# A DLRM interaction tower on one core: tile 0's small fields by 0/1 matrices, t tiles read from `hidden`, layer 0 in six shifted products and a 64-row rest

## The chip, the cores and the metric

The kernel runs on 1 core of one Trainium2 chip. The metric is device microseconds of one execution.

## The reference

2048 samples pick one row of 16 numbers from each of 39 tables. Two "interaction" layers multiply every field with every other, number by number, and sum the products with weights; their outputs, summed over the 16 numbers, and 16 dense features go through three small dense layers.

```python
e = jnp.stack([tbl_0[ids[:, 0]], ..., tbl_38[ids[:, 38]]], axis=1)      # (2048, 39, 16)
def _cin_layer(h, h0, W, b):
    z = jnp.einsum('bhd,bmd->bhmd', h, h0)
    z = z.reshape(z.shape[0], -1, z.shape[-1])
    y = jnp.einsum('oc,bcd->bod', W, z) + b[None, :, None]
    return jax.nn.relu(y)
y0 = _cin_layer(x, x, W0, b0)                       # 128 outputs from 39 * 39 products
next_hidden, direct0 = (y0[:, :64, :], y0[:, 64:, :])
direct1 = _cin_layer(next_hidden, x, W1, b1)        # 128 outputs from 64 * 39 products
z = jnp.sum(jnp.concatenate([direct0, direct1], axis=1), axis=-1)
h = jnp.concatenate([z, dense_ctx], axis=1)
h = jnp.maximum(h @ W_top1 + b_top1, 0.0)
h = jnp.maximum(h @ W_top2 + b_top2, 0.0)
y = h @ W_top3
```

The tables of 19 fields have only 1000 or 1250 rows, the others 12500 or 125000.

## The kernel before, in words

**Tiles.** The samples are cut into 16 tiles of 128. For a tile, GpSimd gathers 39 fields with one indirect DMA each (L418) into `emb`, TensorE transposes the 624 columns (L441, five pieces), ScalarE copies them from PSUM to `x_stage` (L621, L623), and SyncE writes them to DRAM (`x_rows`, L340 to L342). There the row of a field holds its 16 numbers for 128 samples, 2048 values, so a half tile is 8 numbers x 128 samples = 1024 columns.

**Layer 0 of a half.** `x_tiles` has five loads of 117 rows (L352, 468 KB each): three copies of the 39 fields, each copy shifted by another number (`SHIFT_BASE_STEP`). Multiplying two of the five tiles gives 117 pair products in each column. `UNITS0` names seven such pairs of tiles: one alone (a form of 117x1024 on VectorE, L778), and two groups of three, formed bank by bank (four forms of 117x1536). TensorE multiplies them with `w0_sb` into `ps_0` (L449): 7 pairs x 2 banks of 512 columns = 14 products per half. Each such product of whole float32 numbers is two records in the trace.

**Layer 1 of a half.** ScalarE evacuates the 64 hidden outputs to `hidden` (L657). SyncE waits for that, writes `hidden` to DRAM (`y_rows`, L366), waits for the landing and reads it back as four `t_tiles` (L372): row 8u + v of tile j holds hidden row 4u + j, each of 16 rows eight times. Five `s_tiles` (L361) hold the x rows in the other order. `UNITS1` has 20 pairs of an s and a t tile, formed by L778 in 16 granules; half of them are split: ScalarE rounds them to a high part (L637), VectorE subtracts (L817, `low_ring`), and TensorE makes three passes of high and low parts (L459). The others are whole (L449, 20 products). L673 evacuates `ps_1`, L855 and L862 sum over the 16 numbers.

**What sets the order.** Each engine has its own queue of instructions in the order of the program, with waits on semaphores in between. VectorE: layer 0 of a half, layer 1 of the other, in turn. SyncE's order for tile i is `write_x(i+1)`, `load_x(i+1, 0)`, `write_y(i, 1)`, `load_t(i, 1)`, `load_s(i, 1)`, `load_x(i+1, 1)`, `write_y(i+1, 0)`, `load_t(i+1, 0)`, `load_s(i+1, 0)`. x, s and t tiles of a half have one buffer, except t with two; a load waits for the forms that read the old contents. Formed products go through a ring of six slots, `unit_ring`.

**The start and the end.** SyncE loads ids and nine constants; VectorE waits for the latter (L883, L885). Then comes tile 0's gather, and every stage follows it without overlap. After the last tile, `head1`, `head2` and `head3` are the dense layers; in `head3` (L594) products with one output column each are put at output rows 0, 32, 64 and 96.

Of the kernel before, what the change touches and what calls it, by code (L numbers as in the profile page):

```python
# [32 lines left out]
F32 = mybir.dt.float32  # L33
# [6 lines left out]
P = 128  # L40
# [15 lines left out]
XROWS = max(b + s * (GROUPS - 1) for b, s in SHIFT_BASE_STEP) + F  # L56

# [12 lines left out]
UNITS0 = [[(0, 2)], [(0, 3), (1, 3), (2, 3)], [(0, 4), (1, 4), (2, 4)]]  # L70
# [103 lines left out]
def interaction_kernel(nc, *, dense_t, ids, tables, w0_plain, b0, w1_plain, w1_split, b1,  # L174
                       wt1, bt1, wt2, bt2, wt3, ident, out):
    with ExitStack() as ctx:
# [11 lines left out]
        y_dram = nc.dram_tensor("y_rows", [TILES, HALVES, H1, COLS], F32, kind="Internal").ap()  # L188
# [7 lines left out]
        x_tiles = head_tiles[0:P0]  # L196
        s_tiles = sb("s_tiles", [P, RX, COLS])
# [8 lines left out]
        w0_sb = sb("w0_sb", [P0, len(PLAIN0), OUT])  # L206
# [41 lines left out]

        head_banks = [acc[:, q * BANK:(q + 1) * BANK]
# [6 lines left out]
        gather_begun = sem("gather_begun")  # L256
        transpose_begun = sem("transpose_begun")
# [44 lines left out]
        CONSTS_LANDED = 16 * len(consts)  # L302

# [20 lines left out]
        @block.sync
        def _(sp):
            sp.dma_start(ids_ring[:, 0, :], ids[0]).then_inc(first_ids_in, 16)
            for dst, src in consts:
# [15 lines left out]

            def load_x(i, h, last_use=None):
# [675 lines left out]
```

## Time and profile before

| | |
|---|---|
| median of 3 runs | 1536.09 us (1534.59 to 1536.12) |
| the profiled execution | 1536.87 us, its span 1534.9 us |
| TensorE busy | 1445.9 us (94%) |
| VectorE busy | 1409.7 us (92%) |
| ScalarE busy | 546.1 us (36%) |
| GpSimd busy | 1035.8 us (67%) |
| moved by DMA | 254.53 MB |

The time of an execution is that of the whole launch; the span goes from the first to the last instruction of the program. Busy time is the union of an engine's records; TensorE's records are longer than the distance between their starts, so its share says little on how much room it has. All times below are from the span's start, in us unless marked ns.

### The profile page before, as it was taken

Reading aid. Unit: us, or ns where it says so; the run is one execution under the profiler, and the core shown is the slowest. Engines: PE = TensorE matmul, PEld = TensorE weight load, DVE = VectorE, ACT = ScalarE, POOL = GpSimd, SP = SyncE. Lnnn points to the kernel's source line nnn. Section 1 sums busy time; section 2 is a strip of 40 time slices with the busy share of each in tenths; the row PEclk is TensorE's granted clock in tenths of the full one; section 3 lists DMA queues with packets and bytes.
Section 4 is the critical chain, followed back from the end, with each engine's and each line's share of the span. In section 5 each row is a group of like instructions: output and inputs, shape, how many; then the busy total and the mean of one; then the engine's idle time right before and its main releaser. Section 6 shows DMA issues by size and latency. Waiting matters only on the chain.

```text
span 1534.9 us, 14836 instructions
## 1 busy us (share of the span) xinstructions
PE 1445.9 (94%) x4384; PEld 818.7 (53%) x4384; DVE 1409.7 (92%) x1006; ACT 546.1 (36%) x452; POOL 1035.8 (67%) x643
## 2 busy tenths in 40 slices
PE   0189999999999999999999999999999999999999
PEld 0035555555555555555555555555555555555557
DVE  1068999999999999999999999999999999999972
ACT  0022434334333343334233343333233333343346
POOL 7788888888888886798888888885988860000000
PEclk9989999999999999999999999999999999999999
DMA  2478877777777877667768877676667776564500
GB/s 68 107 182 208 196 184 183 184 176 181 184 169 185 195 184 180 176 172 178 183 171 193 191 185 185 157 185 189 173 171 197 183 182 187 161 178 117 151 0 1
DMA packets 105999, 254.53 MB, mean 166 GB/s; under 512 B 19169, under 2 KB 47697, under 8 KB 105962
## 3 DMA queue, kind: packets, MB, share of 16 engines
q1 hardware_dynamic: 85530, 248.83, 62.6%
q0 software_dynamic: 20448, 5.45, 4.5%
q8 instruction: 10, 0.16, 0.0%
q14 instruction: 11, 0.09, 0.0%
HBM read 236.50 MB, written 17.70 MB: 166 GB/s over the span
## 4 chain that ended last, share of the span: by engine, by line
DVE 44%; PE 26%; issue 20%; DMA 5%; POOL 2%; DVEq 1%; SPq 1%; ACT 0%; POOLq 0%; ACTq 0%
DVE unit_ring L778 31%; PE ps L449 16%; DVE low_ring L817 11%; PE ps L459 7%; DMA s_tiles<-x_rows 3%; POOL emb L418 2%; DVE feat_a L862 2%; DMA x_tiles<-x_rows 2%; DVE direct_sums L855 1%; DMA y_rows<-hidden 1%; PE ps L557 0%; PE ps L559 0%; PE ps L558 0%; DVEq L796 0%; PE ps_x L559 0%
## 5 line engine op out<-in xcount | busy, mean ns | idle before, releaser
L418 POOL DMA_INDIRECT emb<-in_tbl,ids_ring x624 | 1026.6, 1645 | 190.1 <-issue 190.1
L449 PE MATMUL ps<-unit_ring,w_sb 128*128 128x512 f32 (+1 forms) x2176 | 986.4, 597 | 27.4 <-DVE unit_ring L778 25.2
L778 DVE TENSOR_TENSOR unit_ring<-s_tiles,t_tiles 128x1024 f32<-128x1024 f32 (+1 forms) x512 | 740.2, 1489 | 0.9 <-DMA s_tiles<-x_rows 0.2
L449 PEld LDWEIGHTS ps<-unit_ring,w_sb 128*128 128x128 f32 (+1 forms) x2176 | 411.7, 191 | 457.6 <-issue 413.2
L637 ACT ACTIVATE high_ring<-unit_ring 128x1536 fp32r<-128x1536 f32 (+1 forms) x256 | 323.8, 1271 | 554.0 <-DVE unit_ring L778 549.3
L817 DVE TENSOR_TENSOR low_ring<-unit_ring,high_ring 128x1536 fp32r<-128x1536 f32 (+1 forms) x256 | 381.4, 1490 | 6.3 <-ACT high_ring L637 6.3
L459 PE MATMUL ps<-high_ring,w_high 128*128 128x512 f32 x640 | 353.7, 553 | 3.6 <-DVE low_ring L817 3.6
L778 DVE TENSOR_TENSOR unit_ring<-x_tiles 117x1536 f32<-117x1536 f32 (+1 forms) x160 | 253.0, 1650 | 70.3 <-DMA x_tiles<-x_rows 70.3
L459 PE MATMUL ps<-low_ring,w_high 128*128 128x512 f32 x640 | 251.9, 394 | 0.0
L459 PE MATMUL ps<-high_ring,w_low 128*128 128x512 f32 x640 | 249.2, 389 | 0.0
L459 PEld LDWEIGHTS ps<-high_ring,w_high 128*128 128x128 f32 x640 | 120.6, 188 | 82.1 <-issue 57.2
L459 PEld LDWEIGHTS ps<-high_ring,w_low 128*128 128x128 f32 x640 | 120.8, 189 | 77.3 <-issue 60.3
L673 ACT ACTIVATE direct<-ps,b_sb 128x1024 f32<-128x1024 f32 x32 | 66.4, 2075 | 216.0 <-PE ps L459 213.6
L459 PEld LDWEIGHTS ps<-low_ring,w_high 128*128 128x128 f32 x640 | 120.0, 187 | 28.3
L657 ACT ACTIVATE hidden<-ps,b_sb 64x1024 f32<-64x1024 f32 x32 | 35.5, 1109 | 135.7 <-PE ps L449 135.7
L661 ACT ACTIVATE direct<-ps,b_sb 64x1024 f32<-64x1024 f32 x32 | 71.5, 2233 | 0.8
L441 PE MATMUL ps_x<-ident_sb,emb 128*128 128x128 f32 (+1 forms) x80 | 11.9, 282 | 54.2 <-DMA emb<-in_tbl,ids_ring 54.2
L862 DVE TENSOR_REDUCE feat_a<-direct 128x2048 f32 (+1 forms) x16 | 36.6, 2285 | 4.9 <-ACT direct L673 4.9
L441 PEld LDWEIGHTS ps_x<-ident_sb,emb 128*128 128x128 f32 (+1 forms) x80 | 9.9, 143 | 56.1 <-issue 54.1
L431 POOL DMA_DIRECT2D ids_ring<-in_ids x15 | 9.0, 601 | 33.7 <-PE ps_x L441 31.2
L914 DVE TENSOR_TENSOR low_ring<-unit_ring,high_ring 128x512 fp32r<-128x512 f32 x16 | 10.8, 690 | 21.4 <-ACT high_ring L741 21.4
L621 ACT ACTIVATE x_stage<-ps_x 128x512 f32<-128x512 f32 x16 | 10.1, 631 | 46.6 <-PE ps_x L441 46.6
(39 smaller groups left out, 196.8 us busy)
## 6 DMA issues: line engine op xcount, KB each, us to landing
s_tiles<-x_rows SPq DMA_DIRECT2D x160, 512.0 KB, 9.8
x_tiles<-x_rows SPq DMA_DIRECT2D x160, 468.0 KB
t_tiles<-y_rows SPq DMA_DIRECT2D x128, 512.0 KB, 8.1
emb<-in_tbl,ids_ring POOLq DMA_INDIRECT x624
x_rows<-x_stage SPq DMA_DIRECT2D x32, 256.0 KB, 2.4
y_rows<-hidden SPq DMA_DIRECT2D x32, 256.0 KB, 6.7
x_tiles<-in_wt SPq DMA_DIRECT2D x2, 512.0 KB, 7.5
x_rows<-x_stage SPq DMA_DIRECT2D x16, 56.0 KB, 2.0
```

The costliest lines, as they stand in the source:

```text
L418: nc.gpsimd.indirect_dma_start(out=emb[i % EMBS][:, f * D:(f + 1) * D], out_offset=None, in_=tables[f], in_offset=bass.IndirectOffsetOnAxi ...
L441: last = nc.tensor.transpose(ps_x[0:lines, t * P:(t + 1) * P], rows[:, t * P:t * P + lines], ident_sb[:])
L449: mm = nc.tensor.matmul(acc[:, q * BANK:(q + 1) * BANK], weights[:, order.index(pair), :], unit_ring[0:rows, slot, n * len(banks) + at, :] ...
L459: mm = nc.tensor.matmul(acc[:, q * BANK:(q + 1) * BANK], weights[:, order.index(pair), :], ring[:, at + n, :], start=False, stop=(last and ...
L637: nc.scalar.activation(high_ring[:, at, :], unit_ring[:, (turn.units + formed - 1) % NUNIT, 0:len(unit), :], ACT.Copy).then_inc(highs_form ...
L657: nc.scalar.activation(hidden[:], ps_0[0:H1, :], ACT.Relu, bias=b0_sb[0:H1]).then_inc(hidden_ready, 1)
L661: nc.scalar.activation(direct0[h * H1:(h + 1) * H1, :].rearrange("p (b d) -> p d b", d=DH), ps_0[H1:P, :].rearrange("p (d b) -> p d b", d=DH),
L673: nc.scalar.activation(direct1[:].rearrange("p h c -> p (h c)").rearrange("p (b d) -> p d b", d=D)[:, h * DH:(h + 1) * DH, :], ps_1[:].rea ...
L778: nc.vector.tensor_tensor(out[:, 0:len(unit) * len(banks), :], operand(left, [a for a, _ in unit]), operand(right, [b for _, b in unit]), ...
L817: nc.vector.tensor_tensor(low_ring[0:rows, at, :], whole.pop(0), high_ring[0:rows, at, :].bitcast(F32), ALU.subtract).then_inc(lows_formed, 1)
L855: nc.vector.tensor_reduce(direct0_sums[:], direct0[:].rearrange("p (b d) -> p b d", d=DH), AX_X, ALU.add).then_inc(sums0, 1)
L862: nc.vector.tensor_reduce(feat_a[:, bass.ds(i * P, P)], direct1[:].rearrange("p h c -> p (h c)").rearrange("p (b d) -> p b d", d=D), AX_X, ...
```

## The change

It has three parts. Fields are put in another order (`field_order`: the 16 small ones last), with the weights' columns to match.

1. **Tile 0's 16 small fields.** GpSimd gathers 23 fields for tile 0 in place of 39 (`POOLED`). The other 16 are made by TensorE: their tables lie in `t_tiles` (125 rows, 8 or 10 table rows on each), the ids are copied to all 125 rows, VectorE compares them with row numbers (L1087; the numbers lie in PSUM) to 0/1 matrices, and TensorE multiplies tables and matrices (L580), four fields side by side at output rows 0, 32, 64 and 96. ScalarE copies the results (L794), SyncE writes them to `x_rows` (L440). ScalarE also starts the tables' load and turns the ids into float32.
2. **t tiles from SBUF.** `y_rows` is gone. A t tile is loaded from `hidden` itself; ScalarE's evacuation to `hidden` waits for the four t loads of the half before, in place of the write of y.
3. **Layer 0.** The shifts are chosen so that two groups of three pairs give nearly all products. Seven spare rows (117 to 123) of three x tiles and a rest of 64 rows give the others. The rest has its own tile, `left_tiles`: two operands of 512 columns, bank 0 of the half on rows 0 to 63 and bank 1 on rows 64 to 127, four loads. VectorE forms it with one product of 128x512, and TensorE multiplies rows 0 to 63 into bank 0 and rows 64 to 127 into bank 1. An x write repeats 3 pieces in place of 4.

```diff
-SHIFT_BASE_STEP = [(9, 1), (24, 1), (18, 2), (24, 3), (4, 3)]
+SHIFT_BASE_STEP = [(0, 1), (3, 1), (6, 1), (0, 0), (17, 0)]
 NX = len(SHIFT_BASE_STEP)
-X_ORDER = (0, 2, 1, 3, 4)
+X_ORDER = (3, 0, 1, 2, 4)
...
+LEFT = (NX, NX)
+LEFT_SHIFTS = (18, 19)
+LEFT_ROWS = 32
+SPARE = F - LEFT_ROWS
+SPARE_FROM = {0: LEFT_ROWS, 3: (LEFT_ROWS + LEFT_SHIFTS[0]) % F, 4: (LEFT_ROWS + LEFT_SHIFTS[1]) % F}
...
-UNITS0 = [[(0, 2)], [(0, 3), (1, 3), (2, 3)], [(0, 4), (1, 4), (2, 4)]]
+UNITS0 = [[LEFT], [(0, 3), (1, 3), (2, 3)], [(0, 4), (1, 4), (2, 4)]]
...
+def left_view(i, h, side, q):
+    rows = x_dram[i]
+    shift, apart = ((0, 0), (LEFT_SHIFTS[0], LEFT_SHIFTS[1] - LEFT_SHIFTS[0]))[side]
+    return bass.AP(rows.tensor, rows.offset + shift * (D * P) + h * COLS + q * BANK,
+                   [[D * P, LEFT_ROWS], [apart * D * P, len(LEFT_SHIFTS)], [1, BANK]])
...
-        def t_view(i, h, j):
-            rows = y_dram[i, h]
-            return bass.AP(rows.tensor, rows.offset + j * COLS, [[RY * COLS, UY], [0, VX], [1, COLS]])
+        def t_view(j):
+            return hidden[j:H1:RY, :].unsqueeze(1).broadcast_to([UY, VX, COLS])
...
             def load_x(i, h, last_use=None):
...
                 sp.wait_ge(x_written, written)
+                for side, q, view in lefts:
+                    sp.dma_start(left_tiles[q * HALF:(q + 1) * HALF, side, :], view).then_inc(left_loaded, 16)
                 for j in X_ORDER:
                     sp.dma_start(x_tiles[:, j, :], views[j]).then_inc(x_loaded[j], 16)
+                    if j in SPARE_FROM:
+                        sp.dma_start(head_tiles[P0:ROWS0, j, :], spares[j]).then_inc(x_loaded[j], 16)
...
-            def write_y(i, h):
-                to = y_dram[i, h]
+            def load_t(i, h):
                 sp.wait_ge(hidden_ready, 2 * i + h + 1)
-                sp.dma_start(to, hidden[:]).then_inc(y_written[h], 16)
...
+            def take_hot():
+                pe.wait_ge(hot_tables_in, 16)
+                for m, chunks in enumerate(HOT_CHUNKS):
+                    pe.wait_ge(hot_formed, SIDE * (m + 1))
...
+                    for c in range(chunks):
+                        for g in range(SIDE):
+                            mm = nc.tensor.matmul(out[g * 32:g * 32 + D, :], part[:, g, c, :], one_hot[m][:, g, c, :],
+                                                  start=(c == 0), stop=(c == chunks - 1))
+                    mm.then_inc(hot_taken, 1)
+
+            def left_part(acc, slot, first):
+                weights = w0_sb[:, PLAIN0.index(LEFT), :]
+                for q in range(NBANK):
+                    rows = slice(q * HALF, (q + 1) * HALF)
+                    mm = nc.tensor.matmul(acc[:, q * BANK:(q + 1) * BANK], weights[rows], unit_ring[rows, slot, 0, :],
+                                          start=first, stop=False)
+                mm.then_inc(plains_used, 1)
...
             def evacuate0(i, turn, tile, h):
-                if not (isinstance(tile, int) and tile == 0):
-                    if h == 0:
-                        act.wait_ge(y_written[1], tile * 16)
-                    else:
-                        act.wait_ge(y_written[0], (tile + 1) * 16)
-                elif h == 1:
-                    act.wait_ge(y_written[0], 16)
+                for j in range(RY):
+                    if h == 1:
+                        act.wait_ge(t_loaded[0][j], (tile + 1) * 16)
+                    elif not (isinstance(tile, int) and tile == 0):
+                        act.wait_ge(t_loaded[1][j], tile * 16)
...
+            for m, chunks in enumerate(HOT_CHUNKS):
...
+                dve.wait_ge(hot_numbers_ready, m // HOT_BATCH + 1)
+                if m == 3:
+                    dve.wait_ge(hot_taken, 1)
+                for g in range(SIDE):
...
+                    nc.vector.tensor_tensor(one_hot[m][:, g, :, :], number.broadcast_to([HOT_ROWS, chunks, P]),
+                                            counts.unsqueeze(2).broadcast_to([HOT_ROWS, chunks, P]),
+                                            ALU.is_equal).then_inc(hot_formed, 1)
```

**Where instructions move.** VectorE from the program's start to the end of tile 0's layer 0, before (a row is a line, an operation, output<-inputs, the output's shape and a count):

```order
L881 MEMSET feat_b 64x2048
L883 TENSOR_TENSOR w_sb<-unit_ring 117x896
L885 TENSOR_TENSOR w_low<-direct,w_high 128x1280
L778 TENSOR_TENSOR unit_ring<-x_tiles 117x1024
L778 TENSOR_TENSOR unit_ring<-x_tiles 117x1536 x4
L778 TENSOR_TENSOR unit_ring<-x_tiles 117x1024
L778 TENSOR_TENSOR unit_ring<-x_tiles 117x1536 x4
```

and now:

```order
L1076 MEMSET feat_b 64x2048
L1087 TENSOR_TENSOR s_tiles<-t_tiles,ps 125x1024 x4
L1087 TENSOR_TENSOR x_tiles<-t_tiles,ps 125x1024 x4
L1087 TENSOR_TENSOR unit_ring<-t_tiles,ps 125x1024 x4
L1087 TENSOR_TENSOR s_tiles<-t_tiles,ps 125x1280 x4
L1091 TENSOR_TENSOR w_sb<-unit_ring 128x896
L1093 TENSOR_TENSOR w_low<-direct,w_high 128x1280
L953 TENSOR_TENSOR unit_ring<-left_tiles 128x512
L967 TENSOR_TENSOR unit_ring<-x_tiles 124x1536 x4
```

Sixteen comparisons stand ahead of the weights' sums, and the form of 117x1024 is one of 128x512, in every half.

TensorE from its start into tile 0's layer 0, now; before, it began with its five transposes (L441) and 14 products per half from there:

```order
L580 MATMUL ps<-s_tiles,t_tiles 16x128 x32
L580 MATMUL ps<-x_tiles,t_tiles 16x128 x32
L580 MATMUL ps<-unit_ring,t_tiles 16x128 x32
L580 MATMUL ps<-s_tiles,t_tiles 16x128 x40
L566 MATMUL ps_x<-ident_sb,emb 128x128 x2
L566 MATMUL ps_x<-ident_sb,emb 112x128
L588 MATMUL ps<-unit_ring,w_sb 128x512 x2
L600 MATMUL ps<-unit_ring,w_sb 128x512 x12
```

The 136 products of the small fields stand ahead of three transposes, and each half has two 64-row products (L588) and twelve whole ones.

SyncE from the second load of x in tile 0 on, before:

```order
L352 DMA x_tiles<-x_rows 117x1x1024 x5
L366 DMA y_rows<-hidden 64x1024
L372 DMA t_tiles<-y_rows 128x1x1024 x4
L366 DMA y_rows<-hidden 64x1024
L372 DMA t_tiles<-y_rows 128x1x1024 x4
```

and now:

```order
L473 DMA left_tiles<-x_rows 64x1x512 x4
L475 DMA x_tiles<-x_rows 117x1x1024
L477 DMA x_tiles<-x_rows 7x1024
L475 DMA x_tiles<-x_rows 117x1x1024
L477 DMA x_tiles<-x_rows 7x1024
L475 DMA x_tiles<-x_rows 117x1x1024 x3
L477 DMA x_tiles<-x_rows 7x1024
L491 DMA t_tiles<-hidden 128x1x1024 x8
```

A load of x is twelve DMAs in place of five, and the two writes of y are gone from between it and the t loads.

## Rows read from the trace of the kernel before

**Rows 1.** The windows: PE, PEld, DVE, ACT, POOL busy us (x), PEclk, DMA share, GB/s.
```profile
200.00:300.00 100.00, 99.87 (x301) 56.10 (x300) 99.94 (x70) 38.21 (x29) 83.23 (x57) 1.00 0.75 186
```

**Rows 2.** The timeline of VectorE, 698 to 788 us: start, duration, line, form, count.
```profile
698.66 3.50 DVE L778 TENSOR_TENSOR unit_ring<-s_tiles,t_tiles 128x1024 f32<-128x1024 f32 x3
...
785.35 3.49 DVE L778 TENSOR_TENSOR unit_ring<-s_tiles,t_tiles 128x1024 f32<-128x1024 f32 x3
```

**Rows 3.** The timeline of TensorE, 698 to 788 us.
```profile
709.60 0.71 PE L441 MATMUL ps_x<-ident_sb,emb 128*128 128x128 f32 x5
710.15 14.76 PE L449 MATMUL ps<-unit_ring,w_sb 117*128 117x512 f32 x34
...
746.71 0.40 PE L459 MATMUL ps<-low_ring,w_high 128*128 128x512 f32 x1
746.99 1.98 PE L449 MATMUL ps<-unit_ring,w_sb 128*128 128x512 f32 x4
```

**Rows 4.** The timeline of all engines, 0 to 60 us.
```profile
14.07 1.09 DVE L883 TENSOR_TENSOR w_sb<-unit_ring 117x896 f32<-117x896 f32 x1 [11.06 <-DMA bt_sb<-in_bt]
...
51.69 0.94 POOL L418 DMA_INDIRECT emb<-in_tbl,ids_ring  x1 [0.31 <-issue]
...
54.17 1.30 PE L441 MATMUL ps_x<-ident_sb,emb 128*128 128x128 f32 x5 [54.17 <-DMA emb<-in_tbl,ids_ring]
...
59.88 0.99 SPq L352 DMA_DIRECT2D x_tiles<-x_rows  x1
```

**Rows 5.** The timeline of VectorE, 52 to 125 us; in brackets the idle time before.
```profile
68.54 1.28 DVE L778 TENSOR_TENSOR unit_ring<-x_tiles 117x1024 f32<-117x1024 f32 x1 [51.67 <-DMA x_tiles<-x_rows]
75.00 6.76 DVE L778 TENSOR_TENSOR unit_ring<-x_tiles 117x1536 f32<-117x1536 f32 x4 [5.19 <-DMA x_tiles<-x_rows]
92.22 1.23 DVE L778 TENSOR_TENSOR unit_ring<-x_tiles 117x1024 f32<-117x1024 f32 x1 [10.45 <-DMA x_tiles<-x_rows]
96.46 6.77 DVE L778 TENSOR_TENSOR unit_ring<-x_tiles 117x1536 f32<-117x1536 f32 x4 [3.02 <-DMA x_tiles<-x_rows]
```

**Rows 6.** Groups of instructions by form: busy us, mean ns | idle before.
```profile
L778 DVE TENSOR_TENSOR unit_ring<-s_tiles,t_tiles 128x1024 f32<-128x1024 f32 x256 | 301.8, 1222 | 0.5
...
L778 DVE TENSOR_TENSOR unit_ring<-x_tiles 117x1024 f32<-117x1024 f32 x32 | 39.2, 1225 | 62.1 <-DMA x_tiles<-x_rows 62.1
...
L914 DVE TENSOR_TENSOR low_ring<-unit_ring,high_ring 128x512 fp32r<-128x512 f32 x16 | 10.8, 690 | 21.4 <-ACT high_ring L741 21.4
...
L920 DVE COPY direct<-ps 128x512 f32<-128x512 f32 x1 | 0.7, 692 | 6.0 <-PE ps L594 6.0
```

**Rows 7.** The timeline of TensorE, 1525 to 1535 us.
```profile
1528.64 0.39 PE L558 MATMUL ps<-high_ring,w_low 128*128 128x512 f32 x1
1528.86 0.39 PE L559 MATMUL ps<-low_ring,w_high 128*128 128x512 f32 x1
1529.18 2.73 PE L594 MATMUL ps<-unit_ring,wt_sb 128*1 128x512 f32 x16
```

**Rows 8.** The windows of L594 alone: PE and PEld, records open in each (x).
```profile
1529.20:1529.60 0.40, 0.40 (x3) 0.08 (x6) 1.00 0.00 0
1529.60:1529.70 0.10, 0.10 (x6) 0.00 (x0) 1.00 0.00 0
```

**Rows 9.** The chain of waits in order of time: start, duration, what.
```profile
57.31 2.56 DMA x_rows<-x_stage
...
550.31 8.24 DMA y_rows<-hidden
563.13 14.15 DMA s_tiles<-x_rows
584.70 3.48 DVE unit_ring L778 x3
```

**Rows 10.** The timeline of SyncE, 700 to 760 us.
```profile
716.83 5.23 SPq L352 DMA_DIRECT2D x_tiles<-x_rows  x5
...
731.58 2.82 SPq L372 DMA_DIRECT2D t_tiles<-y_rows  x4
```

More of the change, by code:

```diff
@@ L64, with field_order @@
 X_WRITES = 3
+ROWS_OF = {1000: (125, 8), 1250: (125, 10)}
+HOT_ROWS = 125
+HOT = (1000, 1000, 1000, 1250)
+SIDE = 4
+POOLED = F - SIDE * len(HOT)
+FIRST_PIECES = -(-POOLED * D // P)
+FIRST_LAST = POOLED * D - (FIRST_PIECES - 1) * P
+HOT_AGAIN = max(0, -(-(XROWS - F - POOLED) // SIDE))
+HOT_CHUNKS = [ROWS_OF[v][1] for v in HOT]
+HOT_TABLE_AT = [sum(SIDE * c * D for c in HOT_CHUNKS[:m]) for m in range(len(HOT))]
+HOT_TABLES = sum(SIDE * c * D for c in HOT_CHUNKS)
+HOT_COUNTS = sorted(set(HOT_CHUNKS))
+HOT_COUNT_AT = {c: sum(HOT_COUNTS[:n]) for n, c in enumerate(HOT_COUNTS)}
+HOT_FIELDS = SIDE * len(HOT)
+HOT_BATCH = 2
+POOLED_AGAIN = min(XROWS - F, POOLED) * D
+assert all(v == rows * c for v, (rows, c) in ROWS_OF.items()) and len(HOT) == 2 * HOT_BATCH
+def field_order(sizes):
+    hot = []
+    for v in HOT:
+        hot += [f for f in range(F) if sizes[f] == v and f not in hot][:SIDE]
+    return [f for f in range(F) if f not in hot] + hot
 RY, RX, UY, VX = 4, 5, 16, 8
[L70 removed]
+UNITS0 = [[LEFT], [(0, 3), (1, 3), (2, 3)], [(0, 4), (1, 4), (2, 4)]]
 UNITS1 = [[(0, j), (1, j), (2, j)] for j in range(RY)] + [[(3, j), (4, j)] for j in range(RY)]
@@ L247, in interaction_kernel @@
         ps_1 = ps("ps_1", [P, COLS])
+        hot_count_ps = ps_1[0:HOT_ROWS, 0:sum(HOT_COUNTS)]
+        hot_ps = [ps_0[:, n * BANK:n * BANK + HOT_BATCH * P] for n in range(2)]
         head_banks = [acc[:, q * BANK:(q + 1) * BANK]
@@ L446, in plain @@
                 unit, banks, _ = granule
+                if unit == [LEFT]:
+                    assert not last
+                    left_part(acc, slot, first)
+                    return
                 for n, pair in enumerate(unit):
                     for at, q in enumerate(banks):
-                        mm = nc.tensor.matmul(acc[:, q * BANK:(q + 1) * BANK], weights[:, order.index(pair), :],
+                        mm = nc.tensor.matmul(acc[:, q * BANK:(q + 1) * BANK], weights[0:rows, order.index(pair), :],
@@ L984 @@
     a = {name: np.asarray(x) for name, x in inputs.items()}
+    order = field_order([a[f"tbl_{f}"].shape[0] for f in range(F)])
+    hot = order[POOLED:]
+    a["L0_rec_W0"] = a["L0_rec_W0"].reshape(OUT, F, F)[:, order][:, :, order].reshape(OUT, F * F)
+    a["L0_rec_W1"] = a["L0_rec_W1"].reshape(OUT, H1, F)[:, :, order].reshape(OUT, H1 * F)
     forward, backward = layer0_rows()
@@ L1007 @@
     }
-    arrays |= {f"tbl_{f}": a[f"tbl_{f}"] for f in range(F)}
+    arrays |= {f"tbl_{f}": a[f"tbl_{f}"] for f in order}
     arrays = {f"in_{name}": np.ascontiguousarray(x) for name, x in arrays.items()}
```

206 lines of the change are left out of this document (166 added, 40 removed).

## The prediction

> **What bounds the kernel now.** I read the busy time by windows first: in 100 us of the middle TensorE is busy for 99.87, VectorE for 99.94, GpSimd for 83.23 [rows 1]. Two engines are at the limit, and a busy TensorE proves little because its records overlap. So I went to the timeline of single instructions for one tile. On VectorE the same form begins at 698.66 and again at 785.35 [rows 2], a period of 86.69 us for a tile (two halves), and in between nearly every product starts where the one before ended. On TensorE the period is the same, with small holes. Its 34 whole records take 14.76 at 0.59 each, so they start (14.76 - 0.59) / 33 = 0.43 apart; four should take 1.88, and those at 746.99 take 1.98; the record ahead of them began at 746.71 and its follower was due 0.23 later, at 746.94 [rows 3]. That is about 0.15 us of waiting in a tile. **VectorE is the bound; TensorE has some 0.15 us to spare in 86.7.** Other engines are off the path: GpSimd's gathers end well before the span does, and in the steady tiles no wait for a transfer shows.
>
> The second place is the start. The first tile's 39 gathers follow one another at 0.94 + 0.31 = 1.25 us, the last at 51.69; TensorE does nothing before its transposes at 54.17, and the rows of x are in DRAM when SP issues the first load at 59.88 [rows 4]. VectorE waits 51.67, 5.19, 10.45 and 3.02 us, all for x loads, and its work goes on without such waits from 96.46 + 6.77 = 103.2 [rows 5].
>
> **Part 1: layer 0's small product, on VectorE.** Per half tile the form over 117x1024 becomes one over 128x512; the four forms of 1536 elements stay (124 rows in place of 117; rows are lanes: 117 and 128 of them take 1225 and 1222 ns for 1024 elements). From 1225 ns the form goes to the 690 of a 128x512 product [rows 6]: 0.535 us less. In the start the gain lies beside waits; in the other 30 of 32 half tiles it is on the bound: 30 x 0.535 = **16.0 us less**. VectorE's tile becomes 85.6 us.
>
> **Part 2: the same product, on TensorE.** Fourteen products per half become twelve plus a pair of 64-row ones on the two halves of the array. One 128x512 product is two records, 2 x 0.43 = 0.86 us [rows 3]. If the pair runs side by side it costs 0.86, and TensorE saves 0.86 per half, 1.72 in a tile. This case has such products once, in the head: L594's run on four strips of columns. Its 16 records would take 16 x 0.43 = 6.9 us end to end, and took 2.73 [rows 7], waits included; three are open up to 1529.6 and six just after, so three first passes ran together and then their second passes [rows 8]. I take side by side. A change into that mode costs 0.09 us: L559 begins at 1528.86, 0.22 after the one before it, the next would be due at 1529.09, and L594 begins at 1529.18 [rows 7]. Two such changes per half are 0.36 in a tile. TensorE's tile: 86.69 - 0.15 - 1.72 + 0.36 = 85.2, still under VectorE's 85.6, so part 1 is kept whole. The bounds: no overlap gives 86.54 + 0.36 = 86.9, TensorE then sets the pace; full overlap gives 85.2. The nearest row is L594's, though it splits columns and not rows, so I take its value.
> Against it stands a rule of the Trainium skill (TensorE: Matmul & The Clock Gate, "What overlaps and what doesn't"): matmuls start and end in program order. By that rule, of a pair A and B, A's second pass would start before B's first, three slots of 0.43 and not two, and the sum would come to 1518; rows 8 speak against it.
>
> **Part 3: the start.** Tile 0 gathers 23 fields, 16 fewer: 16 x 1.25 = 20 us, the last one at about 31.7, transposes possible at 34. Whether the hot path is as early:
> - Transfers: 2.2 MB of constants held VectorE up to 14.07 [rows 4]: issued from 1.2 on, 170 GB/s. Ids spread to 125 rows (1.0 MB) and tables (1.1 MB) come first, on two queues: about 12.5 us. The constants then land at about 24, behind VectorE's new work.
> - VectorE: twelve comparisons of 125x1024 and four of 125x1280, one operand in PSUM. A copy of 512 from PSUM (L920) takes 692 ns and a product from SBUF 690 (L914) [rows 6], so I take SBUF's pace: at 1.14 and 1.40 between starts 12 x 1.14 + 4 x 1.40 = 19.3, from 13.5 to 32.8.
> - TensorE follows each group of four; after the last, ten rounds of four strips. The first five transposes take 1.30, some 0.22 from start to start with 0.42 for one [rows 4]; two passes of 128 columns are 0.43, ten rounds 4.4: end at 37.2. This, not the gather, now ends last; the gathers' 3 us of slack pays if they slow.
> - Transposes 1.1 (three pieces in place of five), staging 1.5 + 0.7, four and four issues on SP at 0.5, and 2.56 to land [rows 9]: the rows are in DRAM at about 44.8. Before: 59.9. **15 us earlier.**
> - Each load_x carries 0.61 MB more (four left tiles, three spare ones) ahead of what the second form waits for: at 186 GB/s [rows 1] up to 3.3 us, less what lies behind it; I take 2.6, paid twice before 103 us, since both loads are waited for [rows 5]: 15 - 5.2 = 9.8. That the t loads no longer wait for a write of y (8.24 us once [rows 9]) is worth nothing here: I find x last in both kernels. Tile 1's x load was just in time; I take 1 us of new stall there, between 0 and 2.3. In all the start gives **9 us**; ends: 13 if the added loads hide, 3 if the gathers slow beside the comparisons as they do in the steady state (57 POOL instructions in 100 us [rows 1], 1.8 each) and the hot tables land 4 us late.
>
> **Part 4: t from `hidden`, loads otherwise.** Gone per half: a 256 KB write, its landing, SP's wait. Added: `hidden` is now held until the four t loads land, so ScalarE's next evacuation (L657) waits for them, and behind it on ScalarE the high parts and with them L817. t is issued at about 725, behind the loads of x, in place of 731.58 [rows 10] and the next evacuation is due a half period of 43 us after the last: hidden by some 20 us, cost nothing. The s loads behind t on the queue are the tight ones: one issued at 563.13 lands 14.15 later, at 577.3, and the layer 1 form that needs it starts at 584.70 [rows 9], 7.4 us of slack. Net traffic is 0.61 - 0.26 - 0.03 = 0.32 MB more per half, 1.7 us: 5.7 left. SP's twelve issues for one load_x, about 8 us in place of 5.23 [rows 10], lie before `hidden` is ready or just past it. Cost nothing. GpSimd and the head are untouched.
>
> **Sum.** The profiled execution took 1536.87 (span 1534.9): 1536.87 - 16.0 - 9 = 1511.9. The median shown is 0.8 lower, so **1511 us**.
>
> **Rivals.**
> 1. *The pair overlaps by half or not at all.* Half (three slots of 0.43): TensorE's tile is 86.06, the steady gain is 15 x 0.63 = 9.4: 1518. None: 86.9, 15 x 0.2 lost: 1530. For it: no row shows row strips. Against: rows 7 and 8. Chances 0.10 and 0.06.
> 2. *The hot products of tile 0 run one by one.* 136 products of two passes: at the 0.11 us of steady transposes (0.71 for five [rows 3]) 30 us and some for the slow first ones: they end near 51, not 37, the start loses 14 and the time is 1525. Chance 0.08. With the gathers and tables late in part 3 instead: 1517, in the forecast's own range.
> 3. *Slower: t loads from SBUF are late.* A 512 KB load takes 2.8 us at 186 GB/s. From `hidden` each reads only 16 rows, each eight times. If the four took 5.7 us more than their 11.3, the s loads behind them come late for the odd half, and from there every us costs 15. At half pace it is 11.3 - 5.7 = 5.6 x 15 = 84: 1595. For it: y's write from the same rows took 8.24 [rows 9]; against: that one stood behind x loads. Chance 0.05. The Trainium skill (SBUF — State Buffer, "Door 1: The DMA port swizzle") says that partitions 0 to 63 reach 8 of 16 ports, some 218 GB/s. That ceiling lies above the 186 seen in rows 1, by an estimate from that page 2.4 us a load; so it gives no stall here, but little room.
> 4. *The change does less than it says:* VectorE's saved 0.535 us turns into waiting for high parts or for tile slots. Then only the start is left, 1527. No row shows VectorE waiting in the steady state. Chance 0.04.
>
> **The numbers.** Forecast (1503 to 1518) 0.67; rivals 0.10, 0.06, 0.08, 0.05, 0.04. Leaving out the slow t loads and the no-overlap case, and a little below, the range is 1503 to 1526. A difference of 0.2% (3 us) is about what can be told from none. Faster: all but rival 3 and some of what is unnamed, 0.91; same 0.03; slower 0.06.
>
> **What would show it.** Right: VectorE's period near 85.6 us per tile with no idle; the two 64-row products' records in pairs a few ns apart, two slots in all; the first x load issued near 45 us and steady work from about 94. Wrong: a VectorE idle time ended by TensorE in every tile (rival 1 or 4); hot products 0.2 us apart one after another (2); idle before forms ended by s or t loads (3); comparisons well over 1.2 us each, or a first x load after 50 us.

## The result: faster, by less than half of the forecast

The changed kernel takes 1528.9 us, the median of 6 runs (1525.98 to 1532.42), beside 1536.11 of the kernel before on the same chip (1534.4 to 1537.1): a ratio of 0.9948, 95% interval 0.9937 to 0.996. The forecast was 1511 (1503 to 1526), so the time lies above the range. The profiled execution took 1525.98, its span is 1524.2 us: 10.7 less than before's 1534.9. It is the fastest of the six, and the medians lie only 7.2 apart.

**The steady state came as forecast.** First VectorE by time in the changed kernel, the same form in two tiles, then the small product's group by lines, from 300 to 1300 us:

```profile
604.23 3.50 DVE L967 TENSOR_TENSOR unit_ring<-s_tiles,t_tiles 128x1024 f32<-128x1024 f32 x3
...
689.84 3.50 DVE L967 TENSOR_TENSOR unit_ring<-s_tiles,t_tiles 128x1024 f32<-128x1024 f32 x3
```

```profile
L953 DVE TENSOR_TENSOR unit_ring<-left_tiles 128x512 f32<-128x512 f32 x23 | 15.7, 681 | 0.0
```

The period is 689.84 - 604.23 = 85.61 us (before 86.69 [rows 2]), the small product takes 681 ns where 690 were forecast, and nothing waits in front of it.

**TensorE has no time to spare any more.** Its timeline at the pair of 64-row products (L588), and the same stretch cut in windows, of that line alone (records in brackets):

```profile
707.98 0.71 PE L557 MATMUL ps_x<-ident_sb,emb 128*128 128x128 f32 x5
708.62 1.13 PE L588 MATMUL ps<-unit_ring,w_sb 64*128 64x512 f32 x4
709.68 0.70 PE L600 MATMUL ps<-unit_ring,w_sb 124*128 124x512 f32 x1
```

```profile
708.60:708.64 0.04, 0.02 (x2) 0.03 (x2) 1.00 0.50 102
708.64:709.14 0.50, 0.50 (x2) 0.28 (x4) 1.00 0.42 69
709.14:709.18 0.04, 0.04 (x4) 0.00 (x0) 1.00 0.12 13
```

A window counts the records that touch it: the first holds the two first passes, the last their ends and the two second passes. So the halves of the array do run side by side, as taken. But the second pair comes 0.53 us behind the first and not 0.43, and the follower starts at 709.68, 1.06 after the pair began where 0.86 was in the sum. Getting into the mode costs 0.10 beside this (0.09 in the sum). The next pair comes 0.33 behind the record before it, and such records are 0.23 apart:

```profile
750.62 0.39 PE L610 MATMUL ps<-high_ring,w_low 128*128 128x512 f32 x1
750.84 0.40 PE L610 MATMUL ps<-low_ring,w_high 128*128 128x512 f32 x1
751.17 1.13 PE L588 MATMUL ps<-unit_ring,w_sb 64*128 64x512 f32 x4
```

**The start came out later, not earlier.** VectorE from the hot part's comparisons to the last wait for x, to be read against [rows 5]:

```profile
26.86 4.61 DVE L1087 TENSOR_TENSOR s_tiles<-t_tiles,ps 125x1024 f32<-125x1024 f32 x4 [23.86 <-ACT t_tiles L786]
...
63.10 0.69 DVE L953 TENSOR_TENSOR unit_ring<-left_tiles 128x512 f32<-128x512 f32 x1 [14.58 <-DMA left_tiles<-x_rows]
73.50 6.76 DVE L967 TENSOR_TENSOR unit_ring<-x_tiles 124x1536 f32<-124x1536 f32 x4 [9.71 <-DMA x_tiles<-x_rows]
89.35 0.69 DVE L953 TENSOR_TENSOR unit_ring<-left_tiles 128x512 f32<-128x512 f32 x1 [9.09 <-DMA left_tiles<-x_rows]
100.77 6.79 DVE L967 TENSOR_TENSOR unit_ring<-x_tiles 124x1536 f32<-124x1536 f32 x4 [10.72 <-DMA x_tiles<-x_rows]
```

The comparisons start at 26.86 and not at 13.5, and the last four forms of x at 100.77 where before they started at 96.46 [rows 5]. What VectorE waited for was ScalarE's conversion of the hot numbers, and that waited for their transfer. ScalarE by time, and the piece that the chain of waits gives to that transfer:

```profile
0.83 0.56 ACTq L780 DMA_DIRECT2D t_tiles<-in_hot_tables  x1
...
17.05 0.19 ACT L782 ACTIVATE ps<-t_tiles 125x18 f32<-125x18 f32 x1 [14.34 <-DMA t_tiles<-in_hot_counts]
25.70 2.00 ACT L786 ACTIVATE t_tiles<-t_tiles 125x1024 f32<-125x1024 int32 x2 [8.46 <-DMA t_tiles<-in_hot_ids]
```

```profile
1.67 24.00 DMA t_tiles<-in_hot_ids
```

Issued at 1.67, landed at 25.67; forecast about 12.5. The queue table for 3 to 13 us shows why that is odd (q10 carries ScalarE's transfer, the hot tables, q1 those of SyncE, the numbers among them; the columns are packets, MB and the share of 16 DMA engines):

```profile
q1 hardware_dynamic: 509, 1.22, 55.9%
q10 hardware_dynamic: 96, 0.84, 30.5%
```

The tables' queue kept 0.305 x 16 = 4.9 engines busy, though it had packets waiting all the while: the load has 125 of them, and 96 passed in these 10 us.

**The bookkeeping.** I split each span where the last four forms of x of tile 0 begin. Before: 96.46, and 1438.4 behind it. After: 100.77, and 1423.4. (The expectations count from the forms of layer 1, 6.7 us further on.) So the work behind that point gave 15.0, and the start took 4.3. The forecast was 16.0 and 9, but its 9 holds 1 us of new stall that lies behind this point; put there, it is 15.0 behind and 9.8 won before. The stall came as 1.42 us of waiting for an s tile:

```profile
155.71 5.09 DVE L967 TENSOR_TENSOR unit_ring<-s_tiles,t_tiles 128x1536 f32<-128x1536 f32 x3 [1.42 <-DMA s_tiles<-x_rows]
```

### The profile page after: what moved, and what is told of

It reads as the page before. It is cut to its first block, busy times and chain, and to the rows that moved or that the text cites. A ratio compares the mean times of both kernels' runs of the same rounds, so it can differ in the third digit from the quotient of the medians.

```text
span 1524.2 us, 15747 instructions
## 1 busy us (share of the span) xinstructions
PE 1437.5 (94%) x4654; PEld 812.5 (53%) x4654; DVE 1411.5 (93%) x1022; ACT 551.3 (36%) x463; POOL 999.7 (66%) x627
## 4 chain that ended last, share of the span: by engine, by line
PE 84%; DVE 8%; DMA 4%; SPq 2%; issue 2%; ACT 0%; DVEq 0%; ACTq 0%
PE ps L600 52%; PE ps L610 26%; DVE unit_ring L967 4%; PE ps L588 2%; DVE low_ring L1009 2%; DMA t_tiles<-in_hot_ids 2%; DMA x_tiles<-x_rows 2%; DMA s_tiles<-x_rows 1%; DVE s_tiles L1087 1%; SPq L475 1%; PE ps_x L557 1%; PE ps L709 0%; PE ps L711 0%; PE ps L710 0%; SPq L473 0%
## 5 line engine op out<-in xcount | busy, mean ns | idle before, releaser
L534 POOL DMA_INDIRECT emb<-in_tbl,ids_ring x608 | 990.5, 1629 | 185.3 <-issue 185.3
L600 PE MATMUL ps<-unit_ring,w_sb 128*128 128x512 f32 (+1 forms) x2048 | 927.7, 596 | 25.7 <-DVE unit_ring L967 23.5
L600 PEld LDWEIGHTS ps<-unit_ring,w_sb 128*128 128x128 f32 (+1 forms) x2048 | 385.7, 190 | 441.1 <-issue 371.0
L967 DVE TENSOR_TENSOR unit_ring<-x_tiles 124x1536 f32<-124x1536 f32 x128 | 216.2, 1748 | 20.4 <-DMA x_tiles<-x_rows 20.4
L588 PE MATMUL ps<-unit_ring,w_sb 64*128 64x512 f32 x128 | 37.1, 656 | 15.8 <-DVE unit_ring L953 12.5
L953 DVE TENSOR_TENSOR unit_ring<-left_tiles 128x512 f32<-128x512 f32 x32 | 21.8, 682 | 23.7 <-DMA left_tiles<-x_rows 23.7
L580 PE MATMUL ps<-s_tiles,t_tiles 125*16 125x128 f32 x144 | 7.7, 407 | 34.2 <-DVE s_tiles L1087 34.2
L1087 DVE TENSOR_TENSOR s_tiles<-t_tiles,ps 125x1024 f32<-125x1024 f32 (+1 forms) x8 | 10.3, 1345 | 23.9 <-ACT t_tiles L786 23.9
```

The costliest lines, as they stand in the source:

```text
L534: nc.gpsimd.indirect_dma_start(out=emb[i % EMBS][:, f * D:(f + 1) * D], out_offset=None, in_=tables[f], in_offset=bass.IndirectOffsetOnAxi ...
L588: mm = nc.tensor.matmul(acc[:, q * BANK:(q + 1) * BANK], weights[rows], unit_ring[rows, slot, 0, :], start=first, stop=False)
L600: mm = nc.tensor.matmul(acc[:, q * BANK:(q + 1) * BANK], weights[0:rows, order.index(pair), :], unit_ring[0:rows, slot, n * len(banks) + a ...
L967: nc.vector.tensor_tensor(out[:, 0:len(unit) * len(banks), :], operand(left, [a for a, _ in unit]), operand(right, [b for _, b in unit]), ...
L1087: nc.vector.tensor_tensor(one_hot[m][:, g, :, :], number.broadcast_to([HOT_ROWS, chunks, P]), counts.unsqueeze(2).broadcast_to([HOT_ROWS, ...
```

## The experiments

Theory (**row count**): a transfer over 125 partitions is dealt to 5 of the 16 DMA engines, so the hot numbers queue behind the hot tables on the same five. Rivals: the **order** (tables ahead of numbers) or the **bytes** of the start. For the rest: TensorE's true bound, what layer 0's loads cost at the start, what t costs. Each time is a median, with the kernel before on the same chip beside it.

### The changed kernel again

> The changed kernel itself, unaltered. Its six times spread over 6.4 us (1525.98 to 1532.42) where the kernel before spread over 2.7. Theory: TensorE and VectorE both need 85.6 us a tile now, so small differences in transfers are no longer taken up by slack; the median again lies in 1526 to 1531 and its spread is over 4 us, with the steady period at 85.6 to 85.7. Rival: the first six were a chance, and the spread is under 3 us like before's.

1527.06 us (1523.09 to 1532.4), before 1537.51: 0.993 (0.991 to 0.995). The spread was there again. In this profile (span 1527.5) the last four forms of x begin at 104.26, and behind that point lie 1423.2 us, 0.2 from the first one:

```profile
104.26 6.76 DVE L967 TENSOR_TENSOR unit_ring<-x_tiles 124x1536 f32<-124x1536 f32 x4 [10.92 <-DMA x_tiles<-x_rows]
```

So two executions of one kernel differ by 3.5 us in the start, where VectorE waits for transfers, and by 3.3 in the span. The idea that lost slack in the steady state causes the spread falls: the period is 85.61 in both.

### Cut the hot loads at row 112

```diff
+HOT_PARTS = ((0, 112), (112, 125))
-sp.dma_start(hot_ids_sb, bass.AP(hot_ids.tensor, hot_ids.offset, [[0, HOT_ROWS], [1, HOT_FIELDS * P]]))\
-    .then_inc(hot_ids_in, 16)
+for lo, hi in HOT_PARTS:
+    sp.dma_start(hot_ids_sb[lo:hi], bass.AP(hot_ids.tensor, hot_ids.offset, [[0, hi - lo], [1, HOT_FIELDS * P]]))\
+        .then_inc(hot_ids_in, 16)
```

(the same for the counts and, on ScalarE, the tables; waits for 32)

> Only the loads of the hot numbers, tables and counts are cut in two by partitions, 0 to 111 and 112 to 124; the bytes, queues and order stay. Theory (row count): 125 rows go to few of the 16 DMA engines: the 8704-byte packets of the tables run 1.8 to 15.7 us and the 8192-byte ones of the numbers 15.3 to 25.0, about five at a time, and the numbers wait behind the tables on those engines. With 112 rows on 16 engines (and 13 on 13) both land by about 13 us, the comparisons start near 14 instead of 26.9, the first load of x is issued near 45 to 47 instead of 57.6, and the time falls by 8 to 12 us to about 1519. Rival (order): the numbers wait for the tables because these are ahead in the queue, however the rows are dealt; then the split moves their landing by under 3 us and the time by under 2. Rival (bytes): the bytes of the start as a whole need till 25; also no change.

1515.71 us (1514.14 to 1520.57): 0.9865 (0.9848 to 0.9883), 11.4 less than the changed kernel: within the 8 to 12 expected, though the time named with them was 1519. The tables' queue from 3 to 6 us, the numbers in the chain of waits, and VectorE:

```profile
q10 hardware_dynamic: 119, 0.85, 96.7%
```

```profile
2.83 10.07 DMA t_tiles<-in_hot_ids
```

```profile
14.09 4.61 DVE L1091 TENSOR_TENSOR s_tiles<-t_tiles,ps 125x1024 f32<-125x1024 f32 x4 [11.08 <-ACT t_tiles L790]
...
27.67 5.67 DVE L1091 TENSOR_TENSOR s_tiles<-t_tiles,ps 125x1280 f32<-125x1280 f32 x4
...
89.62 6.76 DVE L971 TENSOR_TENSOR unit_ring<-x_tiles 124x1536 f32<-124x1536 f32 x4 [10.66 <-DMA x_tiles<-x_rows]
```

and of TensorE and SyncE the last group of hot products and the first load of x:

```profile
33.39 4.01 PE L583 MATMUL ps<-s_tiles,t_tiles 125*16 125x128 f32 x80 [3.65 <-DVE s_tiles L1091]
```

```profile
44.05 2.59 SPq L476 DMA_DIRECT2D left_tiles<-x_rows  x4
```

Now the tables' queue keeps 0.967 x 16 = 15.5 engines busy with the same 125 rows, the numbers land at 12.9 and the comparisons start at 14.09. "Order" and "bytes" as the whole cause are refuted: neither was changed.

### Tables behind the numbers; and both edits

```diff
 sp.dma_start(hot_ids_sb, bass.AP(hot_ids.tensor, hot_ids.offset, [[0, HOT_ROWS], [1, HOT_FIELDS * P]]))\
     .then_inc(hot_ids_in, 16)
+sp.dma_start(hot_tables_sb, hot_tables).then_inc(hot_tables_in, 16)
-act.dma_start(hot_tables_sb, hot_tables).then_inc(hot_tables_in, 16)
```

> Only the load of the hot tables is moved from ScalarE's queue to SyncE's, behind that of the hot numbers; 125 rows each as in the change. Row count theory: the numbers go over the same few engines but first: about 10 us from near 3 us on, so they land at 13 to 15; the tables take the 10 us behind them, landing at 24 to 26, when the first comparisons are done anyway. Comparisons start near 16, the first load near 48, the time is 1519 to 1521. If the bytes as a whole are the limit, the same gain. Order theory: the same gain too. So this run tells a limit of the transfers from one of ScalarE, and beside the split it tells whether the order alone is enough: the row count theory has packets of both loads still about five at a time, the rivals have more.

> Both edits: loads cut at row 112, and the tables on SyncE's queue behind the numbers. Row count theory: the numbers land at 6 to 9, the tables by 13 to 15; comparisons start near 9 to 10, the first load near 42 to 44, the time is about 1516 to 1518 (13 to 15 us of head start, less some 2 to 3 that the second loads of x and the loads of t give back). Order theory: like the order edit alone. If the gathers on GpSimd's queue (23 of them, last at about 37 in the changed kernel) set the first load in place of the hot part, it stays above 46.

1519.26 us (0.9867 to 0.9896), as expected, and 1513.12 us (0.9835 to 0.9862), 3 less than expected. The numbers' piece of the chain, in the first and in the second:

```profile
1.63 15.43 DMA t_tiles<-in_hot_ids
```

```profile
2.52 6.04 DMA t_tiles<-in_hot_ids
```

Order matters too: it alone gives 7.8 us, which fits two loads that share engines. But 125 rows first in line still need till 17.1, and cut at 112 they are there at 8.6. With both edits the gather ends last again: the hot products are done at 32.67, and the transposes begin at 35.02, behind GpSimd's last gather of tile 0.

### Cut at row 62 instead

```diff
-HOT_PARTS = ((0, 112), (112, 125))
+HOT_PARTS = ((0, 62), (62, 125))
```

> As the run that cut the hot loads at row 112, with the same number of transfers and bytes, but cut at row 62. Theory (the rows of a transfer are dealt evenly, to the largest number of engines up to 16 that divides them): 125 rows to 5, 112 to 16, but 62 to 2 and 63 to 9. On two engines 31 packets each of the tables (0.33 us) and then of the numbers take 10 us and 10 us, so the numbers land at 22 to 26 again, the comparisons start at 23 to 27 and the gain of the cut is gone: 1525 to 1529. Rival (two transfers in place of one are what helps, or 125 rows is merely slow as such): as the cut at 112, numbers at 13, 1514 to 1517.

1540.09 us (1535.97 to 1542.09), 1.0013 (1.0003 to 1.0022): slower than the uncut change and than either side expected. From 14 to 22 us the tables' queue, and the numbers in the chain:

```profile
q10 hardware_dynamic: 30, 0.24, 11.0%
```

```profile
2.25 34.57 DMA t_tiles<-in_hot_ids
```

0.110 x 16 = 1.8 engines. This decides between the theory and its rivals: the same bytes in the same number of transfers take 34.57 or 10.07 us by where the rows are cut. The size was missed: the theory had the numbers land at 22 to 26, and they landed at 36.8. SyncE's other transfers run in that time too (its queue has 64.9% from 14 to 22 us); how much of the 11 us is theirs was not taken apart. 5, 16 and 2 engines are what the Trainium skill (DMA: Bandwidth & Descriptors, "Why a DMA increments its semaphore by 16 and not by 1") says: a transfer goes to the largest number of engines up to 16 that divides the slowest dimension of both its sides (125, 112 and 62 here). The traces agree in all three, with 4.9, 15.5 and 1.8 engines of work.

### The parts by themselves

t alone is the kernel before with `load_t` reading `hidden` and no write of y. "No hot part" is the change with `range(F)` gathers and `write_x(0)` in tile 0 (and two x tiles zeroed first, beside the gathers). "Layer 0 alone" is that with t through DRAM as before.

> The kernel before with one part of the change: t tiles read from the rows' buffer in SBUF, no write of them to DRAM. Theory: nothing in the steady state (VectorE is the bound at 86.7 us a tile and the t loads have slack), and at the start the loads of t come after the second loads of x: 0 to -1 us, 1536 to 1538 beside before's 1537.5. Rival (reading 64 partitions of SBUF for 128 is slow, t late each tile): over 1545. Second rival: the DRAM round trip cost bandwidth that the start needs: -2 to -4.

> The change without its hot part: all 39 fields of tile 0 are gathered as before; layer 0 and t as in the change. Theory: the first load is issued near 60 as before, the steady work starts 50 us later at about 110 (in the changed kernel it came 49.9 and 53.2 us behind the first load, in the three runs with early numbers 49.7 to 51.7), and from there to the end it takes 1416 to 1418 in all five profiles of the changed kernel and its edits: 1526 to 1529. So the hot part as placed in the change is worth 0 to 3 us, and with its numbers on time 13. Rival (the hot part costs more elsewhere than it gives, by its traffic and the weights behind it): 1520 to 1524.

> Layer 0 of the change alone: all fields gathered, y rows through DRAM as before. Theory: -16.0 (30 half tiles of 0.535 us less) and +5 to +6 (1 MB more of left tiles and spare rows in the two loads of x at the start) and +1 (stall in tile 1): 1526 to 1529, and the same as the run without the hot part within 1.5 us, as t is worth nothing. Rival (the added transfers of layer 0 cost nothing at the start): 1521 to 1523.

Measured, with before at 1536.79: 1537.37 (0.9992 to 1.001), 1533.54 (0.9961 to 0.9983) and 1532.75 (0.9957 to 0.998). The last four forms of x in the three:

```profile
96.94 6.76 DVE L762 TENSOR_TENSOR unit_ring<-x_tiles 117x1536 f32<-117x1536 f32 x4 [3.90 <-DMA x_tiles<-x_rows]
```

```profile
108.13 6.77 DVE L957 TENSOR_TENSOR unit_ring<-x_tiles 124x1536 f32<-124x1536 f32 x4 [10.91 <-DMA x_tiles<-x_rows]
```

```profile
104.32 6.76 DVE L965 TENSOR_TENSOR unit_ring<-x_tiles 124x1536 f32<-124x1536 f32 x4 [7.82 <-DMA x_tiles<-x_rows]
```

t alone is worth nothing, as forecast. Both others missed their expectation by some 4 us. In layer 0 alone the last forms of x begin at 104.32 where before had 96.46: 7.9 us later and not 5.2, with the first load issued at 60.2 in place of 59.9. And the work behind that point takes 1427.0, 3.6 more than in the change. There the t loads, by way of DRAM, are issued only at 106.28, the s loads behind them, and VectorE waits longer for the s tile (1.42 in the change):

```profile
162.84 5.09 DVE L965 TENSOR_TENSOR unit_ring<-s_tiles,t_tiles 128x1536 f32<-128x1536 f32 x3 [3.70 <-DMA s_tiles<-x_rows]
```

Without the hot part, but with t from `hidden`, the t loads are issued right behind the second loads of x, and x is at 108.13, 3.8 later. That is one profile against one, where the changed kernel alone spreads by 3.5, and the two medians lie 0.8 apart with intervals that overlap. So that t takes transfer time from x is not shown by these runs; it is tested below.

The hot part, by the medians (1533.54 without it, 1528.9 and 1527.06 with it), is worth some 4 to 7 us as it stands, not 0 to 3.

### TensorE's bound: whole products, and a tiny form

```diff
 for q in range(NBANK):
-    rows = slice(q * HALF, (q + 1) * HALF)
-    mm = nc.tensor.matmul(acc[:, q * BANK:(q + 1) * BANK], weights[rows], unit_ring[rows, slot, 0, :],
+    mm = nc.tensor.matmul(acc[:, q * BANK:(q + 1) * BANK], weights, unit_ring[:, slot, 0, :],
```

> The change with its pair of 64-row products replaced by two products over all 128 rows (layer 0's left part is then summed with the wrong weights; every other instruction stays). Theory: side by side the two halves take 0.53 us a pass, two passes, with 0.19 to get in and out, 1.24 us a half tile; one after the other at full height they take four passes of 0.43, 1.72 us. So TensorE's tile grows from 85.6 to 86.5 to 86.6, TensorE alone sets the period, and the time is 13 to 15 us over the changed kernel's: 1540 to 1543. Rival (the halves hardly overlap, TensorE has slack anyway): within 3 us of the changed kernel, 1526 to 1531.

```diff
-nc.vector.tensor_tensor(unit_ring[:, slot, 0, :], left_tiles[:, 0, :], left_tiles[:, 1, :],
+nc.vector.tensor_tensor(unit_ring[:, slot, 0, 0:cols], left_tiles[:, 0, 0:cols], left_tiles[:, 1, 0:cols],
```

(`cols` is 2 in the loop. The first run leaves out the split into halves, the second most of the form; so both sum other numbers, and no other instruction is changed.)

> The change with the form of the left products cut from 512 to 2 columns in the loop (14 tiles; the slot keeps older products there, which is what layer 0 then sums): VectorE has 0.6 us less per half tile and TensorE the same work. Theory (TensorE is at its bound too, 85.6 us a tile with its pair): period stays 85.5 to 85.7, time within 2 us of the changed kernel, 1525 to 1530. Rival (VectorE alone is the bound, TensorE at 85.2 as forecast): the period falls to 85.2 and the time by 5 to 6 us. Second rival (TensorE has more slack than that): by up to 16 us.

1541.79 us (1.0021 to 1.0044) and 1527.81 us (0.9925 to 0.9955; the changed kernel had 1527.06 and 1528.9). The sum over `direct1`, which comes once per tile, in two neighbouring tiles, first with whole products, then with the tiny form:

```profile
651.83 2.28 DVE L1056 TENSOR_REDUCE feat_a<-direct 128x2048 f32 x1
...
738.45 2.28 DVE L1056 TENSOR_REDUCE feat_a<-direct 128x2048 f32 x1
```

```profile
645.98 2.28 DVE L1057 TENSOR_REDUCE feat_a<-direct 128x2048 f32 x1
...
731.64 2.28 DVE L1057 TENSOR_REDUCE feat_a<-direct 128x2048 f32 x1
```

With whole products the tile takes 86.62 us: the pair is worth 1.0 us a tile, some 14 us of time. With VectorE relieved of 1.1 us a tile the period stays at 85.66, and nothing is won. What VectorE no longer spends on the form it waits before the low parts, first in the changed kernel, then with the tiny form (300 to 1300 us, nearly 12 tiles):

```profile
L1009 DVE TENSOR_TENSOR low_ring<-unit_ring,high_ring 128x1024 fp32r<-128x1024 f32 (+1 forms) x188 | 278.0, 1479 | 0.0
```

```profile
L1009 DVE TENSOR_TENSOR low_ring<-unit_ring,high_ring 128x1024 fp32r<-128x1024 f32 (+1 forms) x187 | 276.9, 1481 | 9.7 <-ACT high_ring L818 9.7
```

The period follows TensorE's work and not VectorE's: TensorE is the bound at once. 85.18 (the forecast's tile) + 2 x (1.06 - 0.86) = 85.58 explains all but 0.1 of it.

### What the start still waits for

On the run with both edits:

```diff
 load_x(0, 1, C0.units)
+for j in (3, 0, 1, 2):
+    sp.wait_ge(x_loaded[j], 2 * LANDED[j])
 load_t(0, 0)
```

> On the run with both edits (split and order, 1513.1): SyncE waits until the second loads of x have landed before it issues the first loads of t. Without the hot part, t from the buffer in SBUF issued at 94.9, right behind the second loads of x, went with x landing so that its last forms started at 108.1, while with t through DRAM (loads only at 106) they started at 104.3 and the steady work 2.9 us earlier. Theory (the start is bound by transfers at 200 to 240 GB/s with the queues full, and t takes a share that x needs first): steady work 3 us earlier, 1509.5 to 1511. Rival (t is then late itself, as layer 1 needs three of its tiles at once): 0 to +4, 1513 to 1517.

1509.72 us (0.9811 to 0.9838), and when repeated:

> The base of the run beside it, repeated on the same chip: 1508 to 1511, spread 4 to 7 us. The times of its profiles and of those before it went with where steady work started, not with the 1416 to 1418 us behind that, so a fast profile again shows an early start and the same rest.

1510.86 us (0.981 to 0.9837). The last forms of x in the two profiles (spans 1503.2 and 1509.1):

```profile
80.25 6.76 DVE L973 TENSOR_TENSOR unit_ring<-x_tiles 124x1536 f32<-124x1536 f32 x4 [9.38 <-DMA x_tiles<-x_rows]
```

```profile
84.07 6.76 DVE L973 TENSOR_TENSOR unit_ring<-x_tiles 124x1536 f32<-124x1536 f32 x4 [9.44 <-DMA x_tiles<-x_rows]
```

The median falls by 2 to 3 us against 1513.12, in both trials and as the theory expected; one profile against one would not show it, as a single kernel spreads by 4 us here. So the wait is worth that; that it is x which lands earlier by it is argued, not shown. Two more edits on that base: s tiles 3 and 4 loaded behind t, and the left tiles of tile 0 issued by ScalarE.

```diff
-load_s(0, 0)
+load_s(0, 0, parts=S_FREE[:1])
...
 load_t(0, 0)
+load_s(0, 0, parts=S_FREE[1:])
```

> As the run in which t waits for x, and also the loads of s tiles 3 and 4 of half tile (0,0) moved behind those of t: layer 1 forms with s tiles 0 to 2 first, and 1 MB less stands between the first and the second loads of x. Theory (bytes): x lands up to 1 MB / 215 GB/s = 4.9 us earlier than in the run before it, steady work starts 3 to 5 us earlier: 1505 to 1508, if tiles 3 and 4 still come in time (they are formed with some 12 us after the first product of layer 1). Rival: s tiles 3 and 4 are late and stop VectorE for what was won: 1509 to 1512.

```diff
-load_x(0, 0)
+load_x(0, 0, i_left=False)
...
+act.wait_ge(x_written, 16 * X_WRITES)
+act.wait_ge(hot_written, HOT_WRITTEN)
+first_left(0)
+act.wait_ge(units_formed, C0.units)
+first_left(1)
 evacuate0(0, PROLOGUE, 0, 0)
```

> On the run in which t waits for x: the eight loads of the left tiles of tile 0 are issued by ScalarE (which waits there anyway), bytes unchanged; SyncE issues 9 transfers per load of x, not 13. Theory (issue): SyncE's first x tile is issued 2.6 us earlier in both loads, steady work starts 3 to 5 us earlier, 1505 to 1507 if the base is 1509.7. Rival (bytes at 200 to 240 GB/s set it): within 1 us of the base. Between them, with part of each load bound by either: -1 to -3.

1509.32 us (0.9805 to 0.9831) and 1509.56 us (0.9801 to 0.9828); the base gave 1509.72 and 1510.86. Neither is told from it, and neither brings the 3 to 5 us that its theory expected. The last forms of x:

```profile
82.39 6.77 DVE L974 TENSOR_TENSOR unit_ring<-x_tiles 124x1536 f32<-124x1536 f32 x4 [11.44 <-DMA x_tiles<-x_rows]
```

```profile
83.46 6.81 DVE L984 TENSOR_TENSOR unit_ring<-x_tiles 124x1536 f32<-124x1536 f32 x4 [4.84 <-DMA x_tiles<-x_rows]
```

ScalarE's issues let SyncE's first x tile go 2.6 us earlier, and x was no earlier for it: issuing is not the limit by more than about 1 us. But 1 MB less ahead of x did not bring its 3 to 5 us either, so "bytes alone" is not shown. What makes layer 0's loads cost 7.9 us at the start stays open between their bytes and how they are dealt to engines; x itself is loaded with a slowest dimension of 39, and that was not tried.

## Why the prediction missed, step by step

- **Part 1, right.** 0.535 us per half: the product takes 681 ns, the period is 85.61, and behind the split 15.0 us arrived, which is 16.0 less the stall of 1.
- **Part 2, right in kind, off in size, without effect on the time.** The halves overlap; rows 7 and 8 were the right witnesses for that. In the changed kernel, too, the records begin in pairs 0.53 apart, both first passes and then both second ones. By the Trainium skill (TensorE: Matmul & The Clock Gate, "What overlaps and what doesn't") matmuls start and end in program order; taken pass by pass, these records do not. But a pass costs 0.53 on two half-height strips, so TensorE's tile is 85.6 to 85.7, not 85.2. The forecast had it clear of the bound by 0.4; it is on it. Rival 1 priced the pair at 1.29 (half overlap) or 1.72 (none), with 7 or 19 us of time; it takes 1.06, between full and half overlap, and the time of either did not come.
- **Part 3, first bullet: the step that failed.** "Ids spread to 125 rows (1.0 MB) and tables (1.1 MB) come first, on two queues: about 12.5 us." The rate of 170 GB/s was read from constants of another shape; the tables over 125 rows kept 4.9 of 16 engines busy, the numbers came behind them, and they landed at 25.7. That is 13 us of the 18 between forecast and measurement. With the rows cut at 112 the chain up to the first load came at the times written: comparisons from 14.09 (13.5 forecast) to 33.3 (32.8), hot products to 37.4 (37.2), first load at 44.05 (44.8), and the time was 1515.7, inside the forecast's own range. Two of these are luck. The terms listed between the hot products and the first load add up to 9.9 us end to end, where the sum has 7.6 and the run took 6.6. The other is in the bullet on the hot products.
- **Part 3, the gathers.** The last of tile 0 was to come at 31.7. In the change it comes at 36.1: GpSimd's first one waits for the ids and starts at 8.56, before at 3.89. It cost nothing there, as the hot products end at 50.7.
- **Part 3, the added loads: too small.** 5.2 us forecast, 7.9 by one profile of layer 0 alone (with the first load at nearly the same time).
- **Part 3, hot products on four strips, right; their 4.4 us by luck.** Rival 2, one by one at 0.11 us, would need 8.8 for the 80 records of the last group; it is refuted. The group's piece of the chain in the change and in the run with the tables behind the numbers:

```profile
46.17 4.51 PE ps L580 x80
```

```profile
37.55 2.42 PE ps L581 x80
```

The granted clock was 0.50 from 46 to 50 us in the first and 1.00 from 37.5 to 40 us in the second. The forecast priced the group from transposes at a clock of 1.00; there it takes 2.4, and 4.5 only at half the clock.

- **Part 4, right for the steady state, not for the start.** t costs nothing before and in the loop, rival 3 did not come; at the start, beside layer 0's loads, a wait ahead of the t loads gives 2 to 3 us, so they were not free there. The s loads, put at nothing with 5.7 us to spare, hold VectorE for 1.42 us once; the 1 us of stall that the sum does have was meant for an x load.
- **The range.** The cases of a late start were priced one by one (tables 4 us late, added loads). None priced the hot numbers themselves, at the head of the longest chain, by any row of their own shape.

## What to carry to other kernels

- Before a transfer is priced by a rate, look at the number of its rows: 125 of them had 4.9 engines, 112 had 15.5, 62 had 1.8. Cutting them into 112 and 13 gave 11 us of time, about twice what the hot part had won.
- Where two engines end within 0.5% of each other, cost the relief of one as if the other were next: here 1.1 us a tile off VectorE gave nothing.
- The version with the cut, the tables behind the numbers and t behind x takes 1509.7 and 1510.9 us in two trials, 0.9825 and 0.9824 of before: 27 us less than before, 16 to 19 less than the change.

## What the runs showed of the hardware that I had not expected

- The number of DMA engines that serve a transfer follows the divisors of its row count, down to 1.8 of 16 for 62 rows: 34.57 us against 10.07 for the same numbers, each time behind the tables.
- The same 80 records of narrow products take 4.51 us at a granted clock of 0.50 and 2.42 at 1.00.
- Two 64-row products side by side take 0.53 us a pass where one product of full height takes 0.43.
- The same kernel's start varies by 3 to 4 us between executions (100.77 and 104.26; 80.25 and 84.07), while the 1423 to 1425 us behind it hardly move.
